# State-space stage of a macaron block: the first weighing of each chunk and the normalised rows move from VectorE to ScalarE

## Chip, cores and metric

One core of one Trainium2 chip. The metric is the device time in microseconds of one launch, the median of three runs. The engines are TensorE (PE in the profile), VectorE (DVE), ScalarE (ACT), GpSimd (POOL) and the DMA queue of SyncE (SP).

## What is computed

A block with 4096 tokens of width 256, all in float32. It has three stages: a mixture of experts, a state-space layer with its own feed-forward part, and the mixture of experts again with the same weights. Only the middle stage is touched:

```python
x = x + _L0_attn_ref(_layernorm(x), ...)
# inside, with h = rmsnorm(x, norm1_w):
z = in_proj(h) * sigmoid(gate_proj(h))                 # 512 channels
dt = softplus(z @ dt_w.T + dt_b)
B, C = split(z @ x_proj_w.T)                           # 16 states each
dA = exp(dt[..., None] * A);  dBz = (dt * z)[..., None] * B
h[l] = dA[l] * h[l-1] + dBz[l]                         # along the 4096 tokens, per channel and state
y = einsum('bldn,bln->bld', h, C) + z * Dp
x = residual + y @ out_proj.T
x = x + feed_forward(rmsnorm(x, ffn_norm_w))
```

## The kernel before

The function mamba does the middle stage. It cuts the tokens into 8 chunks of 512 (CHUNKS, CH), each of four groups of 128 tokens (CT). A chunk is 64 units (UNITS): state n = 0 to 15 times channel block k = 0 to 3. Each engine has its own hand-written program that goes through slots u = 0 to 63 of a chunk, and in each slot it issues its share of the scan for that unit, of the front of the next chunk (its layer norm, projections and softplus) and of the back of the chunk before (output projection, feed-forward). The table AT says in which slot each step of front and back is issued. Nothing is moved at run time: an engine takes its instructions in this order, and a wait stops all that is queued behind it on that engine.

For one unit, ScalarE makes dA (decay, L1132, one slot ahead, into one of two PSUM banks), GpSimd makes dB (input_of_scan, L1011, three slots ahead, four buffers), VectorE scans (L1384), TensorE transposes the states five slots later into one of two banks pH (states and turn, L1165), and VectorE adds them seven slots later to acc, weighed with C (weigh, L1399). For n = 0 there is nothing to add to yet, so units 0 to 3 of a chunk, in slots 7 to 10, use a multiplication that overwrites acc (L1396). It must first wait until TensorE has transposed the old acc of the chunk before (sum_turn in slots 5 to 8, L1231, semaphore s_yT). A bank pH is free for the transposes two units on once weigh has read it (states waits for s_acc).

The layer norm of the next chunk: bn_stats in slot 0 (L1314), bn_aggr and two small tensor_scalar in slot 1 (L1318, L1321, L1323), the power on GpSimd in slot 2 (L983), and in slot 3 four tensor_scalar of 128x256 on VectorE, subtract the mean and multiply by rstd, into hrow (L1330). TensorE transposes hrow in slot 14, ScalarE copies that to hT (L1055) and, in slot 20, scales the rows to yln (L1049). For the first chunk of all, the front runs by itself before any scan.

SyncE's queue brings the row of B for state n to all partitions (Bn, L932, two buffers). For n = 2 it then stores the finished rows of two chunks before, waits for that store, and loads xb (L940, L924); the row for n = 3 is queued behind these. The store waits for the second x2 on VectorE (L1360, slot 5).

Of the kernel before, what the change touches and what calls it, by code (L numbers as in the profile page):

```python
# [22 lines left out]
P = 128  # L23
T = 4096
D = 256
DC = D // P
# [73 lines left out]
def moe(nc, tag, src, dst, normed, slots, weights, fixed, const, W, s_fixed, later=()):  # L100
# [613 lines left out]
CT = CH // P  # L714
CHUNKS = T // CH
UNITS = N * EB
F_LAST = F - (FB - 1) * P

TURN_LAG, SUM_LAG, KEEP_LAG = 5, 7, 1


AT = {
    "statistics": 0, "variance": 1, "pow": 2, "layernorm": 3, "ratio": 4, "front_turn": 14, "hT": 14, "gate": (16, 20, 24, 29), "in": (18, 22, 26, 31),
    "gate_exp": (18, 22, 26, 31), "gate_ln": (19, 23, 27, 32), "gate_sigmoid": (20, 24, 28, 33),
    "z": (21, 25, 29, 32), "residual": 20, "C": 37, "C_copy": 39, "B": 33, "B_copy": 35,
    "dt": (35, 37, 40, 42, 45, 48, 50, 53), "dt_exp": (39, 44, 50, 55), "dt_log": (40, 46, 51, 56),
# [21 lines left out]
def mamba(nc, src, dst, b_rows, w, ffn, const, s_weights):  # L748
# [14 lines left out]
    with phase(nc) as new, ExitStack() as ctx:  # L763
# [36 lines left out]
        ve = sb("ve", [P, 2, CT])  # L800
        rstd = sb("rstd", [P, 2, CT])
        ratio = sb("ratio", [P, CT])
        sq = sb("sq", [P, D])
        ssq = sb("ssq", [P, CT])
        ms = sb("ms", [P, CT])
# [75 lines left out]
        s_state = sem("state")  # L881
        s_ht = sem("ht")
        s_acc = sem("acc")

        block = ctx.enter_context(nc.Block())

        def chunks(eng, slots):

# [143 lines left out]
        def _(act):  # L1032
# [7 lines left out]
            act.wait_ge(s_neg, 2)  # L1040

            def front(u, c, q, alone=False):
                if u == AT["residual"]:

                    if not isinstance(c, int) or c > 1:
                        act.wait_ge(s_xa, 2 * (c - 1))
                    act.wait_ge(s_ratio, c + 1)
                    for t in range(CT):
                        a.activation(yln[:, q, t, :], hrow[:, t, :], ACT.Copy, scale=ratio[:, t:t + 1]).then_inc(s_y, 1)  # L1049
                if u == AT["hT"]:  # L1050
                    for d in range(DC):
                        act.wait_ge(s_fullF[d], c * F_USES[d] + 1)

                        wait(act, s_fullF[0], c * F_USES[0])
                        a.activation(hT[:, d, :], pF[d][:, :], ACT.Copy, scale=w["norm1"][:, d:d + 1]).then_inc(s_hT, 1)  # L1055
                for b in range(EB):
                    n = c * EB + b
                    if u == AT["gate_exp"][b]:
                        act.wait_ge(s_fullF[1], c * F_USES[1] + 2 + b)

                        wait(act, s_z, n)
                        a.activation(eF[:, :], front_bank(1, b, alone)[:, :], ACT.Exp, scale=-1.0).then_inc(s_eF, 1)

                    if u == AT["gate_ln"][b]:
                        act.wait_ge(s_eF, n + 1)
                        a.activation(eF[:, :], eF[:, :], ACT.Ln, bias=1.0).then_inc(s_lnF, 1)
                    if u == AT["gate_sigmoid"][b]:
                        act.wait_ge(s_lnF, n + 1)
                        a.activation(eF[:, :], eF[:, :], ACT.Exp, scale=-1.0).then_inc(s_sigF, 1)
                    if u == AT["dt_exp"][b]:  # L1070
                        bank = DT_BANK[b]
                        act.wait_ge(s_fullF[bank], (c + 1) * F_USES[bank] - EB // 2 + b // 2 + 1)

                        wait(act, s_gain, n)
                        a.activation(ea[:, :], pF[bank][:, :], ACT.Abs, bias=w["dt_b"][:, b:b + 1]).then_inc(s_ea0, 1)
                        a.activation(dt[:, q, b, :], pF[bank][:, :], ACT.Relu, bias=w["dt_b"][:, b:b + 1]).then_inc(s_relu, 1)
                        act.wait_ge(s_ea0, n + 1)
                        a.activation(ea[:, :], ea[:, :], ACT.Exp, scale=-1.0).then_inc(s_ea, 1)
                    if u == AT["dt_log"][b]:
                        act.wait_ge(s_ea, n + 1)  # L1080
                        act.wait_ge(s_relu, n + 1)

                        wait(act, s_log, n)
                        a.activation(el[:, :], ea[:, :], ACT.Ln, bias=1.0).then_inc(s_el, 1)
                        wait(act, s_dt, n)
                        a.activation(eo[:, :], ea[:, :], ACT.Copy, bias=1.0).then_inc(s_eo, 1)
                if u == AT["B_copy"]:
                    act.wait_ge(s_fullF[0], (c + 1) * F_USES[0] - EB // 2 - 1)

                    wait(act, s_bt, 16 * c)  # L1090
                    wait(act, s_C, c)
                    a.activation(Bt[:, :], pF[0][0:2 * N, :], ACT.Copy).then_inc(s_Bt, 1)
# [33 lines left out]
            def decay(u, c, q):  # L1126
# [4 lines left out]
                wait(act, s_scan, U - A_BANKS + 1)  # L1131
                a.activation(dA[u % A_BANKS][:, :], dt[:, q, k, :], ACT.Exp, scale=negA[:, k * N + n:k * N + n + 1]).then_inc(s_dA, 1)  # L1132

            def keep_state(u, c):

                n, _, _, U = of(c, 0, u)
                act.wait_ge(s_scan, U + 1)
                a.activation(state[:, n, :], h[:, n % H_BUFS, :, CH - 1], ACT.Copy).then_inc(s_state, 1)

            def slots(c, q, has_front, has_back, has_end):  # L1140
                for u in range(UNITS):
# [2 lines left out]
                    kept = u - KEEP_LAG  # L1144
                    if kept % EB == EB - 1 and (kept >= 0 or has_back):
                        keep_state(kept, c)
                    if has_front:
                        front(u, c + 1, 1 - q)
                    if has_back:
# [10 lines left out]
        def _(pe):  # L1160
# [57 lines left out]
            def back(u, c, q, alone=False):  # L1218
                for t in range(CT):
                    if u == AT["sum_turn"][t]:  # L1220

                        pe.wait_ge(s_acc, UNITS * (c + 1) - CT + t + 1)
                        if t == 0:

                            wait(pe, s_x2, 2 * c)
# [43 lines left out]
            def states(v, c):  # L1269
# [1 line left out]
                n, t, _, V = of(c, 0, v)  # L1271
                pe.wait_ge(s_scan, V - t + EB)

                wait(pe, s_acc, V - HT_BANKS + 1)
                turn(pH[v % HT_BANKS], [h[:, n % H_BUFS, k, t * P:(t + 1) * P] for k in range(EB)]).then_inc(s_ht, 1)

            def slots(c, q, has_front, has_back, has_end):
# [27 lines left out]
        def _(dve):  # L1305
# [4 lines left out]
            def front(u, c, q, alone=False):  # L1310
# [4 lines left out]
                if u == AT["variance"]:  # L1315
# [5 lines left out]
                    v_.tensor_scalar(ve[:, 0, :], mv[:, :, 1], LN_EPS, None, ALU.add).then_inc(s_ve, 1)  # L1321

                    v_.tensor_scalar(ve[:, 1, :], mv[:, :, 1], 1.0 + RMS_EPS, RMS_EPS * LN_EPS, ALU.mult, ALU.add).then_inc(s_ve, 1)  # L1323
                if u == AT["layernorm"]:
                    dve.wait_ge(s_rstd, c + 1)

                    wait(dve, s_hT, DC * c)
                    wait(dve, s_y, CT * c)
                    for t in range(CT):
                        v_.tensor_scalar(hrow[:, t, :], xf[:, t, :], mv[:, t, 0:1], rstd[:, 1, t:t + 1],  # L1330
                                         ALU.subtract, ALU.mult).then_inc(s_ln, 1)
                for b in range(EB):
                    if u == AT["z"][b]:
                        dve.wait_ge(s_sigF, c * EB + b + 1)
# [52 lines left out]
            def weigh(v, c, q):  # L1387

                n, t, q, V = of(c, q, v)
                dve.wait_ge(s_ht, V + 1)  # L1390
                C_n = C[:, q, t, n:n + 1]
                if n == 0:

                    if not isinstance(c, int) or c > 0:
                        dve.wait_ge(s_yT, (c - 1) * CT + t + 1)
                    v_.tensor_scalar(acc[:, t, :], pH[v % HT_BANKS][:, :], C_n, None, ALU.mult).then_inc(s_acc, 1)  # L1396
                else:
                    dve.wait_ge(s_acc, V - CT + 1)
                    v_.scalar_tensor_tensor(acc[:, t, :], pH[v % HT_BANKS][:, :], C_n, acc[:, t, :],  # L1399
                                            op0=ALU.mult, op1=ALU.add).then_inc(s_acc, 1)  # L1400

            def slots(c, q, has_front, has_back, has_end):
                for u in range(UNITS):
# [106 lines left out]
```

## Time and profile before

| | us |
|---|---|
| median of 3 runs | 2608.53 (2608.06 to 2610.88) |
| the profiled execution, its own time | 2610.49 |
| its span in the profile | 2608.7 |
| VectorE busy over the span | 1490.8 (57%) |
| TensorE busy over the span | 2229.3 (85%) |
| ScalarE busy over the span | 890.6 (34%) |

The middle stage lies between about 650 and 1920 us of the span. In the two stages beside it VectorE is lightly used, so shares over the whole span say little on the stage that is changed; the rows below are therefore taken by chunk and by slot. An idle time stands in square brackets with the engine and the line that ended it. The starts of consecutive instructions on one engine show what a step takes in its queue: neighbouring instructions overlap by some 0.08 us, so durations alone count too much.

### The profile page before, as it was taken

To read this page: it belongs to the slowest core of one execution; us is meant where nothing else is said; L and a number is where in the kernel's file an instruction comes from. 1 tells how busy PE (TensorE), PEld (TensorE's weight loads), DVE (VectorE), ACT (ScalarE), POOL (GpSimd) and SP (SyncE) were. 2 spreads that over 40 slices of the span, in tenths; PEclk is the share of its full clock that TensorE was granted. 3 is DMA by queue.
4 is the path that set the end of the run, shared out by engine and by line. 5 is a ranking of instruction groups with operands and counts; after the bars stand their busy time and mean duration, and the time that the engine had idled before them with its cause. 6 is when DMAs were issued, how large, how long until landed. Compare 5 with 4: busy or idle time off the path is not lost. (4 is left out here: it accounts for less than half of the span.)

```text
span 2608.7 us, 31171 instructions
## 1 busy us (share of the span) xinstructions
PE 2229.3 (85%) x8348; PEld 1337.9 (51%) x8349; DVE 1490.8 (57%) x2206; ACT 890.6 (34%) x1615; POOL 1317.6 (51%) x1094
## 2 busy tenths in 40 slices
PE   7999999997566787878878787886787999999998
PEld 3565666664233535445454544544443565666665
DVE  5212222222499899998989999899925212222222
ACT  3111222221455563545556354554423111222221
POOL 1722444443268676675857667586401722444443
PEclk9999999999777798988979898897887999999999
DMA  5323222222111111011111111111005322222222
GB/s 189 122 78 108 44 44 44 44 45 38 58 44 42 35 27 53 29 45 36 28 53 29 53 29 46 26 29 48 21 18 189 122 78 67 44 44 44 44 44 34
DMA packets 94340, 144.72 MB, mean 55 GB/s; under 512 B 13808, under 2 KB 69808, under 8 KB 91792
## 3 DMA queue, kind: packets, MB, share of 16 engines
q1 hardware_dynamic: 62800, 105.87, 12.5%
q0 software_dynamic: 31424, 37.53, 8.9%
q8 instruction: 46, 0.75, 0.1%
q14 instruction: 70, 0.57, 0.1%
HBM read 102.70 MB, written 40.65 MB: 55 GB/s over the span
## 5 line engine op out<-in xcount | busy, mean ns | idle before, releaser
L1011 POOL TENSOR_TENSOR b_dB<-b_dtz,b_Bn 128x512 f32<-128x512 f32 x512 | 662.3, 1298 | 377.4 <-DVE b_h L1384 310.8
L1384 DVE TENSOR_TENSOR_SCAN b_h<-b_dA,b_state,b_dB 128x512 f32<-128x512 f32 x512 | 650.1, 1270 | 23.6 <-ACT b_dA L1132 17.8
L1165 PE MATMUL b_pH<-const,b_h 128*128 128x128 f32 x2048 | 366.1, 312 | 289.2 <-DVE b_acc L1399 243.5
L1165 PEld LDWEIGHTS b_pH<-const,b_h 128*128 128x128 f32 x2048 | 266.9, 159 | 474.3 <-issue 211.0
L1132 ACT ACTIVATE b_dA<-b_dt,b_negA 128x512 f32<-128x512 f32 x512 | 350.8, 688 | 415.7 <-DVE b_h L1384 413.3
L1399 DVE SCALAR_TENSOR_TENSOR b_acc<-b_pH,b_C,b_acc 128x512 f32<-128x512 f32 x480 | 349.9, 729 | 27.2 <-PE b_pH L1165 26.4
L320 POOL DMA_INDIRECT x<-a_ys,a_slot_ids x71 | 112.5, 1585 | 153.6 <-DVE a_ys L692 141.9
L320 POOL DMA_INDIRECT out<-c_ys,c_slot_ids x71 | 112.4, 1583 | 153.4 <-DVE c_ys L692 142.0
L661 DVE TENSOR_TENSOR c_hs<-c_sg,c_pU 128x512 f32<-128x512 f32 x71 | 48.8, 688 | 238.1 <-PE c_pU L455 238.1
L661 DVE TENSOR_TENSOR a_hs<-a_sg,a_pU 128x512 f32<-128x512 f32 x71 | 48.8, 688 | 236.6 <-PE a_pU L455 236.6
L312 POOL DMA_INDIRECT c_xs<-normed_c,c_slot_ids x71 | 69.4, 978 | 155.2 <-PE c_pX L446 154.1
L312 POOL DMA_INDIRECT a_xs<-normed_a,a_slot_ids x71 | 69.4, 978 | 153.5 <-PE a_pX L446 152.3
L455 PE MATMUL a_pG<-Wa,a_xT 128*128 x284 | 137.1, 605 | 0.9 <-DVE a_xT L655 0.7
L455 PE MATMUL c_pG<-Wc,c_xT 128*128 x284 | 137.0, 605 | 0.9 <-DVE c_xT L655 0.7
L464 PE MATMUL a_pY<-Wa,a_hT 128*128 x568 | 134.5, 380 | 0.8 <-ACT a_hT L372 0.8
L464 PE MATMUL c_pY<-Wc,c_hT 128*128 x568 | 134.5, 380 | 0.8 <-ACT c_hT L372 0.8
L455 PE MATMUL c_pU<-Wc,c_xT 128*128 x284 | 133.4, 592 | 0.0
L455 PE MATMUL a_pU<-Wa,a_xT 128*128 x284 | 133.4, 592 | 0.0
L372 ACT ACTIVATE c_hT<-c_pH 128x512 f32<-128x512 f32 x71 | 42.4, 597 | 247.7 <-PE c_pH L473 247.7
L372 ACT ACTIVATE a_hT<-a_pH 128x512 f32<-128x512 f32 x71 | 42.4, 597 | 247.7 <-PE a_pH L473 247.7
L1202 PE MATMUL b_pF<-b_z,w_dt_w 128*128 128x512 f32 x256 | 122.5, 606 | 0.4 <-DVE b_C L1344 0.4
L464 PEld LDWEIGHTS c_pY<-Wc,c_hT 128*128 128x128 f32 x568 | 102.5, 190 | 12.5 <-issue 1.5
(292 smaller groups left out, 3470.4 us busy)
## 6 DMA issues: line engine op xcount, KB each, us to landing
b_Bn<-b_rows SPq DMA_DIRECT2D x128, 256.0 KB, 3.3
Wa<-moe SPq DMA_DIRECT2D x9, 1536.0 KB, 7.5
Wc<-moe SPq DMA_DIRECT2D x9, 1536.0 KB, 7.2
a_x_all<-x SPq DMA_DIRECT2D x8, 512.0 KB, 8.3
normed_a<-a_xnb SPq DMA_DIRECT2D x8, 512.0 KB, 2.9
x<-a_ys SPq DMA_DIRECT2D x16, 256.0 KB, 2.2
b_xf<-x SPq DMA_DIRECT2D x8, 512.0 KB, 4.8
b_xb<-x SPq DMA_DIRECT2D x8, 512.0 KB
```

Of the source, the lines that this page charges most:

```text
L312: nc.gpsimd.indirect_dma_start(out=xs[:, i % 2, :], out_offset=None, in_=normed, in_offset=bass.IndirectOffsetOnAxis(ap=slot_ids[:, i:i + ...
L320: nc.gpsimd.indirect_dma_start(out=dst, out_offset=bass.IndirectOffsetOnAxis(ap=slot_ids[:, i:i + 1], axis=0), in_=ys[:, i % 2, :], in_off ...
L372: nc.scalar.activation(hT[:, :], pH[:, :], ACT.Copy).then_inc(Q["hT"], 1)
L455: last = nc.tensor.matmul(bank[:, :], xT[:, c * P:(c + 1) * P], expert(e, at + c * H, H), start=(c == 0), stop=(c == DC - 1))
L464: last = nc.tensor.matmul(pY[:, 0:D], hT[:, k * P:(k + 1) * P], expert(e, 2 * UP + k * D, D), start=(k == 0), stop=(k == HC - 1))
L661: nc.vector.tensor_tensor(hs[:, :], sg[:, :], pU[:, :], ALU.mult).then_inc(Q["h"], 1)
L1011: g.tensor_tensor(dB[:, u % B_BUFS, :], dtz[:, q, k, :], Bn[:, n % 2, :], ALU.mult).then_inc(s_dB, 1)
L1132: a.activation(dA[u % A_BANKS][:, :], dt[:, q, k, :], ACT.Exp, scale=negA[:, k * N + n:k * N + n + 1]).then_inc(s_dA, 1)
L1165: last = t_.transpose(bank[:, i * P:(i + 1) * P], part, ident)
L1202: last = t_.matmul(pF[DT_BANK[b]][:, :], w["dt_w"][:, d, b * P:(b + 1) * P], z[:, q, d, :], start=(d == 0), stop=(d == EB - 1))
L1384: v_.tensor_tensor_scan(h[:, n % H_BUFS, k, :], dA[u % A_BANKS][:, :], dB[:, u % B_BUFS, :], initial=state[:, n, k:k + 1], op0=ALU.mult, o ...
L1399: v_.scalar_tensor_tensor(acc[:, t, :], pH[v % HT_BANKS][:, :], C_n, acc[:, t, :], op0=ALU.mult, op1=ALU.add).then_inc(s_acc, 1)
```

## The change

ScalarE makes the four first weighings of each chunk (weigh_first, slots 7 to 10, an activation Copy with C as its scale, from pH to acc) and the four normalised rows (slot 5 instead of 3, activation Identity with scale rstd and bias nmr = -mean * rstd). VectorE makes nmr with one small scalar_tensor_tensor in slot 3. Two semaphores are new, first and nmr; s_acc now counts only the 60 weighings of a chunk that VectorE still makes, and the helper taken says for which of the two a reader of acc or pH waits. The diff, cut to its core:

```diff
--- before.py
+++ after.py
@@ -714,13 +714,14 @@
 CT = CH // P
 CHUNKS = T // CH
 UNITS = N * EB
+WEIGHED = UNITS - CT
 F_LAST = F - (FB - 1) * P
 
 TURN_LAG, SUM_LAG, KEEP_LAG = 5, 7, 1
 
 
 AT = {
-    "statistics": 0, "variance": 1, "pow": 2, "layernorm": 3, "ratio": 4, "front_turn": 14, "hT": 14, "gate": (16, 20, 24, 29), "in": (18, 22, 26, 31),
+    "statistics": 0, "variance": 1, "pow": 2, "shift": 3, "layernorm": 5, "ratio": 4, "front_turn": 14, "hT": 14, "gate": (16, 20, 24, 29), "in": (18, 22, 26, 31),
     "gate_exp": (18, 22, 26, 31), "gate_ln": (19, 23, 27, 32), "gate_sigmoid": (20, 24, 28, 33),
     "z": (21, 25, 29, 32), "residual": 20, "C": 37, "C_copy": 39, "B": 33, "B_copy": 35,
     "dt": (35, 37, 40, 42, 45, 48, 50, 53), "dt_exp": (39, 44, 50, 55), "dt_log": (40, 46, 51, 56),
@@ -800,6 +801,7 @@
         ve = sb("ve", [P, 2, CT])
         rstd = sb("rstd", [P, 2, CT])
         ratio = sb("ratio", [P, CT])
+        nmr = sb("nmr", [P, CT])
         sq = sb("sq", [P, D])
         ssq = sb("ssq", [P, CT])
         ms = sb("ms", [P, CT])
@@ -881,8 +883,20 @@
         s_state = sem("state")
         s_ht = sem("ht")
         s_acc = sem("acc")
+        s_first = sem("first")
+        s_nmr = sem("nmr")
 
         block = ctx.enter_context(nc.Block())
+
+        def taken(eng, v, c):
+
+
+            before = v // UNITS
+            v %= UNITS
+            if v < CT:
+                wait(eng, s_first, (c + before) * CT + v + 1)
+            else:
+                wait(eng, s_acc, (c + before) * WEIGHED + v - CT + 1)
 
         def chunks(eng, slots):
 
@@ -1040,6 +1054,14 @@
             act.wait_ge(s_neg, 2)
 
             def front(u, c, q, alone=False):
+                if u == AT["layernorm"]:
+                    act.wait_ge(s_fld, 16 * (c + 1))
+                    act.wait_ge(s_nmr, c + 1)
+
+                    wait(act, s_hT, DC * c)
+                    wait(act, s_y, CT * c)
+                    for t in range(CT):
+                        a.activation(hrow[:, t, :], xf[:, t, :], ACT.Identity, bias=nmr[:, t:t + 1], scale=rstd[:, 1, t:t + 1]).then_inc(s_ln, 1)
                 if u == AT["residual"]:
 
                     if not isinstance(c, int) or c > 1:
@@ -1131,6 +1153,14 @@
                 wait(act, s_scan, U - A_BANKS + 1)
                 a.activation(dA[u % A_BANKS][:, :], dt[:, q, k, :], ACT.Exp, scale=negA[:, k * N + n:k * N + n + 1]).then_inc(s_dA, 1)
 
+            def weigh_first(v, c, q):
+
+                act.wait_ge(s_ht, c * UNITS + v + 1)
+                act.wait_ge(s_C, c + 1)
+                if not isinstance(c, int) or c > 0:
+                    act.wait_ge(s_yT, (c - 1) * CT + v + 1)
+                a.activation(acc[:, v, :], pH[v % HT_BANKS][:, :], ACT.Copy, scale=C[:, q, v, 0:1]).then_inc(s_first, 1)
+
             def keep_state(u, c):
 
                 n, _, _, U = of(c, 0, u)
@@ -1144,6 +1174,8 @@
                     kept = u - KEEP_LAG
                     if kept % EB == EB - 1 and (kept >= 0 or has_back):
                         keep_state(kept, c)
+                    if 0 <= u - SUM_LAG < CT:
+                        weigh_first(u - SUM_LAG, c, q)
                     if has_front:
                         front(u, c + 1, 1 - q)
                     if has_back:
@@ -1219,7 +1251,7 @@
                 for t in range(CT):
                     if u == AT["sum_turn"][t]:
 
-                        pe.wait_ge(s_acc, UNITS * (c + 1) - CT + t + 1)
+                        pe.wait_ge(s_acc, WEIGHED * (c + 1) - CT + t + 1)
                         if t == 0:
 
                             wait(pe, s_x2, 2 * c)
@@ -1271,7 +1303,8 @@
                 n, t, _, V = of(c, 0, v)
                 pe.wait_ge(s_scan, V - t + EB)
 
-                wait(pe, s_acc, V - HT_BANKS + 1)
+                if v >= HT_BANKS or not isinstance(c, int) or c > 0:
+                    taken(pe, v - HT_BANKS, c)
                 turn(pH[v % HT_BANKS], [h[:, n % H_BUFS, k, t * P:(t + 1) * P] for k in range(EB)]).then_inc(s_ht, 1)
 
             def slots(c, q, has_front, has_back, has_end):
@@ -1321,14 +1354,11 @@
                     v_.tensor_scalar(ve[:, 0, :], mv[:, :, 1], LN_EPS, None, ALU.add).then_inc(s_ve, 1)
 
                     v_.tensor_scalar(ve[:, 1, :], mv[:, :, 1], 1.0 + RMS_EPS, RMS_EPS * LN_EPS, ALU.mult, ALU.add).then_inc(s_ve, 1)
-                if u == AT["layernorm"]:
+                if u == AT["shift"]:
                     dve.wait_ge(s_rstd, c + 1)
 
-                    wait(dve, s_hT, DC * c)
-                    wait(dve, s_y, CT * c)
-                    for t in range(CT):
-                        v_.tensor_scalar(hrow[:, t, :], xf[:, t, :], mv[:, t, 0:1], rstd[:, 1, t:t + 1],
-                                         ALU.subtract, ALU.mult).then_inc(s_ln, 1)
+                    wait(dve, s_ln, CT * c)
+                    v_.scalar_tensor_tensor(nmr[:, :], mv[:, :, 0], -1.0, rstd[:, 1, :], op0=ALU.mult, op1=ALU.mult).then_inc(s_nmr, 1)
                 for b in range(EB):
                     if u == AT["z"][b]:
                         dve.wait_ge(s_sigF, c * EB + b + 1)
@@ -1387,17 +1417,12 @@
             def weigh(v, c, q):
 
                 n, t, q, V = of(c, q, v)
+                if n == 0:
+                    return
                 dve.wait_ge(s_ht, V + 1)
-                C_n = C[:, q, t, n:n + 1]
-                if n == 0:
-
-                    if not isinstance(c, int) or c > 0:
-                        dve.wait_ge(s_yT, (c - 1) * CT + t + 1)
-                    v_.tensor_scalar(acc[:, t, :], pH[v % HT_BANKS][:, :], C_n, None, ALU.mult).then_inc(s_acc, 1)
-                else:
-                    dve.wait_ge(s_acc, V - CT + 1)
-                    v_.scalar_tensor_tensor(acc[:, t, :], pH[v % HT_BANKS][:, :], C_n, acc[:, t, :],
-                                            op0=ALU.mult, op1=ALU.add).then_inc(s_acc, 1)
+                taken(dve, v - CT, c)
+                v_.scalar_tensor_tensor(acc[:, t, :], pH[v % HT_BANKS][:, :], C[:, q, t, n:n + 1], acc[:, t, :],
+                                        op0=ALU.mult, op1=ALU.add).then_inc(s_acc, 1)
 
             def slots(c, q, has_front, has_back, has_end):
                 for u in range(UNITS):
```

## Rows read from the trace of the kernel before

**Rows 1.** The page: busy times.
```profile
PE 2229.3 (85%) x8348; PEld 1337.9 (51%) x8349; DVE 1490.8 (57%) x2206; ACT 890.6 (34%) x1615; POOL 1317.6 (51%) x1094
```

**Rows 2.** Windows: PE, PEld, DVE, ACT, POOL busy, granted clock, DMA share, GB/s.
```profile
1608.00:1760.00 152.00, 120.68 (x498) 74.12 (x497) 140.55 (x164) 81.26 (x153) 103.05 (x81) 0.89 0.13 36
1760.00:1906.00 146.00, 103.64 (x441) 70.85 (x442) 127.57 (x149) 54.04 (x102) 72.41 (x58) 0.81 0.13 38
...
1004.00:1006.00 2.00, 2.00 (x11) 1.64 (x10) 2.00 (x4) 0.86 (x3) 1.44 (x2) 0.50 0.13 44
```

**Rows 3.** Groups by line, 700 to 1860 us: busy, mean ns | idle before, releaser.
```profile
L1384 DVE TENSOR_TENSOR_SCAN b_h<-b_dA,b_state,b_dB 128x512 f32<-128x512 f32 x501 | 636.2, 1270 | 23.6 <-ACT b_dA L1132 17.8 <-POOL b_dB L1011 3.6 <-DVE b_stats L1314 1.4
...
L1132 ACT ACTIVATE b_dA<-b_dt,b_negA 128x512 f32<-128x512 f32 x502 | 344.1, 688 | 406.8 <-DVE b_h L1384 404.4 <-DVE b_dt L915 2.1
L1399 DVE SCALAR_TENSOR_TENSOR b_acc<-b_pH,b_C,b_acc 128x512 f32<-128x512 f32 x461 | 336.1, 729 | 24.2 <-PE b_pH L1165 23.4
...
L1055 ACT ACTIVATE b_hT<-b_pF,w_norm 128x512 f32<-128x512 f32 x14 | 9.6, 688 | 32.2 <-PE b_pF L1165 32.2
```

**Rows 4.** Timeline of chunk 2, slots 1 to 4: start, us, instruction.
```profile
992.09 0.17 DVE L1321 TENSOR_SCALAR b_ve<-b_mv 128x4 f32<-128x4 f32 x1
...
994.20 1.27 DVE L1384 TENSOR_TENSOR_SCAN b_h<-b_dA,b_state,b_dB 128x512 f32<-128x512 f32 x1
...
995.55 1.27 POOL L1011 TENSOR_TENSOR b_dB<-b_dtz,b_Bn 128x512 f32<-128x512 f32 x1 [0.26 <-DVE b_h L1384]
996.04 1.91 DVE L1330 TENSOR_SCALAR b_hrow<-b_xf,b_mv,b_rstd 128x256 f32<-128x256 f32 x4
...
997.87 1.27 DVE L1384 TENSOR_TENSOR_SCAN b_h<-b_dA,b_state,b_dB 128x512 f32<-128x512 f32 x1
```

**Rows 5.** Timeline of chunk 3: the first of its four rows alone.
```profile
1148.90 0.94 DVE L1330 TENSOR_SCALAR b_hrow<-b_xf,b_mv,b_rstd 128x256 f32<-128x256 f32 x1
```

**Rows 6.** Timelines around two of the 32 L1341: VectorE, then GpSimd beside the second.
```profile
1103.09 0.74 DVE L1341 SCALAR_TENSOR_TENSOR b_eo<-b_eo,b_ea 128x512 f32<-128x512 f32 x1
...
1116.55 1.35 DVE L1341 SCALAR_TENSOR_TENSOR b_eo<-b_eo,b_ea 128x512 f32<-128x512 f32 x1
...
1116.09 1.26 POOL L1011 TENSOR_TENSOR b_dB<-b_dtz,b_Bn 128x512 f32<-128x512 f32 x1
```

**Rows 7.** Timeline of chunk 2, slots 5 to 12 (second x2, first weighing, sums, dB, scans).
```profile
1000.90 0.65 DVE L1360 TENSOR_TENSOR b_xb<-b_xb,b_pK 128x512 f32<-128x512 f32 x1
...
1003.97 1.27 DVE L1384 TENSOR_TENSOR_SCAN b_h<-b_dA,b_state,b_dB 128x512 f32<-128x512 f32 x1
...
1005.16 0.72 DVE L1396 TENSOR_SCALAR b_acc<-b_pH,b_C 128x512 f32<-128x512 f32 x1
...
1005.50 0.63 PE L1231 MATMUL b_pF<-const,b_acc 128*128 128x128 f32 x2
...
1005.80 1.27 DVE L1384 TENSOR_TENSOR_SCAN b_h<-b_dA,b_state,b_dB 128x512 f32<-128x512 f32 x1
...
1008.48 0.38 PE L1231 MATMUL b_pF<-const,b_acc 128*128 128x128 f32 x2
...
1009.71 4.94 POOL L1011 TENSOR_TENSOR b_dB<-b_dtz,b_Bn 128x512 f32<-128x512 f32 x4 [3.12 <-DMA b_Bn<-b_rows]
...
1014.45 1.27 DVE L1384 TENSOR_TENSOR_SCAN b_h<-b_dA,b_state,b_dB 128x512 f32<-128x512 f32 x1
```

**Rows 8.** Timeline of chunk 0: normalised rows, then four scans with nothing between them.
```profile
714.23 2.74 DVE L1330 TENSOR_SCALAR b_hrow<-b_xf,b_mv,b_rstd 128x256 f32<-128x256 f32 x4
...
716.89 4.79 DVE L1384 TENSOR_TENSOR_SCAN b_h<-b_dA,b_state,b_dB 128x512 f32<-128x512 f32 x4
```

**Rows 9.** Timeline of the first front, by itself.
```profile
657.71 1.38 DVE L1330 TENSOR_SCALAR b_hrow<-b_xf,b_mv,b_rstd 128x256 f32<-128x256 f32 x4 [1.87 <-POOL b_rstd L983]
...
666.94 1.69 ACT L1049 ACTIVATE b_yln<-b_hrow,b_ratio 128x256 f32<-128x256 f32 x4
```

**Rows 10.** Timeline of chunk 2, slot 16: the scan behind ScalarE's copy of hT.
```profile
1025.81 1.28 DVE L1384 TENSOR_TENSOR_SCAN b_h<-b_dA,b_state,b_dB 128x512 f32<-128x512 f32 x1 [2.63 <-ACT b_dA L1132]
```

## The prediction

> **What bounds the kernel now.** I read the page first, but only for where not to look: over the whole span TensorE is busiest [rows 1], and that share comes mostly from the two expert stages, where VectorE has little to do. The change lies in the middle stage, so I read windows by chunk. In chunk 6 (1608 to 1760 us) VectorE is busy 140.55 of 152 us, 92%, TensorE 79%, ScalarE 53% and GpSimd 68% [rows 2]. Then I asked who waits for whom: of the 406.8 us that ScalarE sits idle before its decays, 404.4 are put down to the scan on VectorE, while VectorE itself waits only 23.6 us before the scans and 24.2 before the weighings in the whole stage [rows 3]. VectorE's queue sets the time, chunk after chunk. What leaves that queue shortens the stage by its step in the queue, unless another engine's answer then comes too late. So the work is to find what each slot's scan would wait for once VectorE is earlier.
>
> **The normalised rows, slot 3.** In chunk 2 the scan of slot 3 starts at 994.20 and that of slot 4 at 997.87: 3.67 us [rows 4]. A slot with one scan and one weighing takes 1005.80 - 1003.97 = 1.83 [rows 7]. So the four instructions cost 1.84 us of VectorE's queue and go.
>
> In their place comes nmr, 128x4 from two SBUF tiles. No such instruction is in the trace. From below: a tensor_scalar of that size takes 0.17 us [rows 4], some 0.1 in the queue. From above: an instruction can be held by GpSimd. The first of the four rows alone took 0.94 in chunk 3 [rows 5], where the four together took 1.38 with GpSimd all but idle [rows 9]; and a 128x512 scalar_tensor_tensor of two SBUF tiles takes 0.74 at 1103.09 but 1.35 at 1116.55, where it met a GpSimd product that had begun at 1116.09 and ended at 1117.35 [rows 6]. At nmr's place the same kind of product runs from 995.55 to 996.82, and nmr would start at 996.04 [rows 4]. Held to 996.82 it costs 0.78 and its own 0.1, so up to 0.95. I take 0.85, since the held row is the same kind of instruction, with the same partner, at about the same phase (0.46 us in there, 0.49 here). The place yields 1.84 - 0.85 = 1.0 us a chunk; without the hold 1.7.
>
> The Trainium skill bears on this: "SBUF — State Buffer", section "Who interferes with whom", says that VectorE with two SBUF inputs and a GpSimd instruction that reads SBUF exclude each other for the whole instruction. By that rule the hold comes in every chunk, by the 0.17 us row it does not, and the total would be 2583 or 2578; rows 6 bear the rule out, so it is my forecast's side.
>
> On ScalarE, four activations of 128x256 with one scale from SBUF take 1.69 us together [rows 9]; with a bias from SBUF as well I allow 1.7 to 2.2 as my bound (half of the 128x512 activation with scale, 0.69 [rows 3], is the least one could take, a whole one the most, times four: 1.4 to 2.8). They come behind the decay for scan 6 and ahead of that for scan 7. Scan 4 ends, decay 6 takes 0.7, the rows 2, decay 7 another 0.7: 3.4 us after the end of scan 4. Scan 7 starts 1003.97 - 999.14 = 4.83 after it in chunk 2 [rows 4, 7]. So they are hidden with 1.4 us left, and hrow is not read before slot 14. If this cover were gone, each us beyond it would be one of scan 7. In chunk 0 it is partly gone: there are no weighings before slot 7, four scans follow each other at (4.79 - 1.28) / 3 = 1.17 us [rows 8], scan 7 would start 2.4 us after the end of scan 4, and waits about 1.0.
>
> **The four first weighings, slots 7 to 10.** Each is worth the difference between a slot with it and one without, 1.83 - 1.17 = 0.66 [rows 7, 8], though the instruction lasts 0.72 [rows 7]. Four make 2.64 us a chunk, in all eight chunks.
>
> The added wait: ScalarE now waits for a bank pH and for TensorE's sum turn t (s_yT) before first weighing t, with the decay for scan u + 2 queued behind it; that scan waits for the decay, and TensorE's next transposes wait for the bank. A weighing from PSUM to SBUF on ScalarE costs 0.69, as the nearest row (hT, PSUM to SBUF with a scale) [rows 3]. I walked the four slots in chunk 2, TensorE at the low clock of 0.50 [rows 2], with scan 7 left at 1003.97: sum turn 1 ends 1006.1 [rows 7], the first weighing of it 6.9, decay 10 at 7.6; scan 10 could start at 1003.97 + 3 x 1.17 = 1007.5, so it waits 0.1. The next sum turn ends 7.8, weighing 8.5, decay 11 at 9.2, needed at 9.4. The last sum turn, 1008.48 + 0.38 = 1008.9 [rows 7], is needed by the first z update in slot 10 at 8.8. So some 0.25 us a chunk go back; 0 if TensorE is faster there, 1.0 if each step of the chain is 0.25 later. I take 2.64 - 0.25 = 2.4.
>
> **The transfer of B's row behind the store.** It hangs on the second x2 at 1000.90, which keeps its distance to the slots after it: GpSimd waits for it and starts dB of unit 12 at 1009.71, done 1.27 later, 10.1 us behind x2. Scan 12 stands 1014.45 - 1000.90 = 13.55 behind it [rows 7] and comes to 11.15. That leaves 1.0 us, and it is the next thing that is late. Store, load and row are the same transfers at the same places, so I cost it at nothing while those 1.0 us last.
>
> **The rest.** In the first front there is nothing to hide behind: four rows on VectorE from 657.71 take 1.38 [rows 9]; now nmr and then ScalarE, about 2 us. 0.6 us are lost, once (0.4 to 1.5). The stall before scan 16, 2.63 us behind ScalarE's hT copies, which wait for TensorE's turns [rows 10], keeps its size: TensorE is idle before it and follows VectorE. The new counts of s_acc and the other waits name the same events; they cost nothing.
>
> **The sum.** Chunks 1 to 6: 6 x (1.0 + 2.4) = 20.4. Chunk 7 has no next front: 2.4. Chunk 0: its rows stand for 716.89 - 714.23 = 2.66 [rows 8], less 0.95 for nmr and 1.0 for scan 7's wait, and 2.4: 3.1. Less 0.6 at the start: 25.3 us. The profiled execution, 2610.49, would become 2585.2; it lies 2 us above the median of the runs, 2608.53, which becomes 2583.2.
>
> **The rivals.**
> (a) nmr isn't held and the chain through ScalarE adds nothing: 6 x (1.7 + 2.64) + 2.64 + 2.66 - 0.1 - 1.0 + 2.64 - 0.4 = 32.5, to 2576. If in slots 14 to 16 the clock were also at its high level, the turns (0.63 a pair low, 0.38 high [rows 7]) would cut some 1 us of the 2.63 in seven chunks: 2569. For it: the pause of TensorE beside the rows gets shorter. Against: VectorE's queue in slots 11 to 14 is as it was, and it makes TensorE's pauses there.
> (b) B's row is late. If it lands 2 us later with the slots closed up, 1.0 is covered and 1.0 is lost in each of the chunks 2 to 7: 6, to 2589. If all of the weighings' gain goes there, 6 x 2.4 = 14.4, to 2598: freed time that hides only a transfer. For it: GpSimd waits 3.12 us for this row now. Against: its issue and its neighbours are unchanged.
> (c) Slower: the handover becomes one serial loop. A slot would then be transposes (1.1 at the low clock), sum turn (1.3), first weighing (0.7) and decay (0.7), 3.8 us against 1.83 now; four of them lose 7.9 us a chunk against 1.0 won at nmr, 6.9 x 7 or about 50 us: 2658. It decides from a slot average of 1.83 + 1.0 / 4 = 2.1 us in slots 7 to 10. Against: the banks are two, and TensorE puts sum turn t ahead of the next transposes, so two steps of the loop always overlap.
> (d) Little happens since the ScalarE steps push other late work: within 5 us of now, 2606. There is no row for it; ScalarE is busy half the time.
>
> **How the numbers follow.** Forecast 0.62, (a) 0.14, (b) 0.16, (c) 0.03, (d) 0.05. The likeliest is 2583. The forecast's own range takes nmr at 0.1 to 0.95 and the chain at 0 to 1.0 a chunk, 2577 to 2589; the range for 8 in 10 goes into (a) and (b): 2574 to 2592. A measurement of this kernel can tell about 0.2%, 5.2 us, from no change. Faster by more: forecast, (a) and nearly all of (b), 0.92; the same 0.04; slower 0.04, from (c) and a little of (d).
>
> **What would show it.** In the timeline of a steady chunk: nmr with 0.9 to 1.0 us, not 0.2, and scan 4 2.7 us after scan 3; the four scans of slots 7 to 10 at 1.2 us with one wait for dA of 0.1 to 0.3; dB of unit 12 ending before scan 12 starts, with no wait for POOL there; a chunk 3.4 us shorter than 152 to 153. ScalarE busy should grow by 40 us, VectorE's shrink by 33 to 41. The prediction is wrong if nmr is short, if waits for POOL L1011 stand before scan 12, or if slots 11 and later change their length.

## The result and the profile after

The changed kernel takes 2584.72 us (2584.03 to 2586.49, 6 runs) against 2608.99 us beside it (2603.59 to 2614.67, 6 runs): a ratio of 0.9907, 95% interval 0.9894 to 0.992. The forecast was 2583.0 with a range of 2574 to 2592. The profiled execution took 2584.41 us, its span 2582.6, where the one before had 2610.49 and 2608.7.

The page's head and VectorE's and ScalarE's groups, 700 to 1840 us, answer to [rows 1, 3]:

```profile
PE 2216.3 (86%) x8348; PEld 1328.8 (51%) x8349; DVE 1459.2 (57%) x2150; ACT 922.8 (36%) x1679; POOL 1315.2 (51%) x1094
```

```profile
L1414 DVE TENSOR_TENSOR_SCAN b_h<-b_dA,b_state,b_dB 128x512 f32<-128x512 f32 x504 | 637.9, 1270 | 25.5 <-ACT b_dA L1154 19.3 <-POOL b_dB L1025 4.0 <-DVE b_stats L1347 1.4
...
L1162 ACT ACTIVATE b_acc<-b_pH,b_C 128x512 f32<-128x512 f32 x32 | 21.6, 674 | 1.1 <-PE b_pF L1263 0.9
...
L1064 ACT ACTIVATE b_hrow<-b_xf,b_nmr,b_rstd 128x256 f32<-128x256 f32 x28 | 14.4, 585 | 0.0
```

VectorE lost 31.6 us of busy time and waits before its scans hardly more than it did: 25.5 us against 23.6. One first weighing is 0.67 us on ScalarE, one normalised row 0.585. The timeline of chunk 2, slots 3 to 12, answers to [rows 4, 7]. Its start is some 6 us earlier in the span, so only distances compare:

```profile
988.31 1.27 DVE L1414 TENSOR_TENSOR_SCAN b_h<-b_dA,b_state,b_dB 128x512 f32<-128x512 f32 x1
...
989.66 1.27 POOL L1025 TENSOR_TENSOR b_dB<-b_dtz,b_Bn 128x512 f32<-128x512 f32 x1 [0.26 <-DVE b_h L1414]
990.14 0.81 DVE L1361 SCALAR_TENSOR_TENSOR b_nmr<-b_mv,b_rstd 128x4 f32<-128x4 f32 x1
...
990.88 1.27 DVE L1414 TENSOR_TENSOR_SCAN b_h<-b_dA,b_state,b_dB 128x512 f32<-128x512 f32 x1
...
992.81 2.06 ACT L1064 ACTIVATE b_hrow<-b_xf,b_nmr,b_rstd 128x256 f32<-128x256 f32 x4
...
993.90 0.65 DVE L1390 TENSOR_TENSOR b_xb<-b_xb,b_pK 128x512 f32<-128x512 f32 x1
...
994.78 0.67 ACT L1154 ACTIVATE b_dA<-b_dt,b_negA 128x512 f32<-128x512 f32 x1
...
996.98 4.79 DVE L1414 TENSOR_TENSOR_SCAN b_h<-b_dA,b_state,b_dB 128x512 f32<-128x512 f32 x4
...
1002.66 4.94 POOL L1025 TENSOR_TENSOR b_dB<-b_dtz,b_Bn 128x512 f32<-128x512 f32 x4 [3.07 <-DMA b_Bn<-b_rows]
...
1004.83 1.27 DVE L1414 TENSOR_TENSOR_SCAN b_h<-b_dA,b_state,b_dB 128x512 f32<-128x512 f32 x1
```

Two places give the gain. Scan 3 to scan 4 is 990.88 - 988.31 = 2.57 us, before 3.67 [rows 4]: 1.10 less. nmr takes 0.81 though it handles four numbers a partition: it begins at 990.14, in the middle of a GpSimd product that ends at 990.93. And scans 7 to 10 stand in one row of four, 1.17 apart, with no wait; from the second x2 to scan 12 it is 1004.83 - 993.90 = 10.93 us, before 13.55 [rows 7]: 2.62 less.

I read the start of every one of the 512 scans from both timelines, and took for each chunk how much shorter the way from its scan 0 was:

| chunk | to scan 4 | to scan 12 | to scan 28 | to scan 40 | to scan 63 |
|---|---|---|---|---|---|
| 0 | 2.05 | 3.59 | 3.59 | 3.59 | 3.62 |
| 1 | 1.09 | 3.65 | 3.54 | 3.50 | 3.51 |
| 2 | 1.08 | 3.71 | 3.51 | 5.42 | 5.42 |
| 3 | 1.16 | 3.79 | 4.08 | 2.27 | 2.26 |
| 4 | 1.09 | 3.72 | 3.27 | 3.25 | 3.25 |
| 5 | 1.11 | 3.74 | 3.23 | 3.22 | 3.22 |
| 6 | 1.09 | 3.65 | 3.48 | 3.38 | 3.40 |
| 7 | -0.06 | 2.58 | 2.93 | 3.13 | 3.13 |

To scan 12 the chunks gain 28.4 us in all, from scan 0 of the first to scan 63 of the last 27.4. The stage's first scan comes 1.23 later (707.16 against 705.93): 0.5 of it lies in the stage before, 0.7 in the first front. That leaves 26.1, the difference of the spans. The medians differ by 24.3; the six times of before spread over 11 us.

The two odd chunks, 2 and 3, differ in slots where the diff changes nothing. Windows of slots 28 to 32 and 32 to 36 (PE, PEld, DVE, ACT, POOL busy, granted clock, DMA share, GB/s), of chunk 2 and chunk 3 of the kernel before:

```profile
1053.98:1061.91 7.93, 5.96 (x19) 2.91 (x18) 7.93 (x11) 3.82 (x8) 5.10 (x5) 0.80 0.11 33
1061.91:1075.25 13.34, 10.54 (x33) 4.47 (x32) 9.32 (x12) 5.64 (x11) 5.09 (x5) 0.88 0.06 20
...
1207.22:1215.15 7.93, 5.96 (x23) 3.13 (x22) 7.93 (x10) 3.94 (x8) 5.10 (x5) 1.00 0.11 33
1215.15:1226.80 11.65, 8.85 (x29) 3.94 (x28) 9.33 (x13) 5.49 (x10) 5.10 (x5) 0.85 0.07 23
```

and of the changed kernel, chunk 2 and then chunk 3:

```profile
1044.56:1052.50 7.94, 5.91 (x23) 3.13 (x22) 7.94 (x11) 3.89 (x8) 5.10 (x5) 1.00 0.10 33
1052.50:1064.14 11.64, 8.84 (x29) 3.93 (x28) 9.32 (x13) 5.49 (x10) 5.09 (x5) 0.85 0.10 23
```

```profile
1191.82:1199.75 7.93, 5.90 (x19) 2.96 (x18) 7.93 (x10) 3.47 (x8) 5.09 (x5) 0.78 0.15 33
1199.75:1213.09 13.34, 10.54 (x33) 4.49 (x32) 9.33 (x12) 5.95 (x11) 5.08 (x5) 0.88 0.09 20
```

Where the granted clock stayed at its high level in slots 28 to 32, the next four slots of these chunks take 11.65 us; where it fell for part of them, 13.34. Either kernel has two chunks of the slow kind among chunks 1 to 6, 2 and 5 before and 3 and 5 after; the traces of the experiments below have none to three. A second swing of the same size lies in slots 36 to 40: in chunks 1 to 6 of all twelve traces they take 11.0 to 11.3 us where the mean granted clock of slots 32 to 36 was 0.85 to 0.89, and 9.5 to 9.6 where it was 1.00, which happens in no chunk of these two kernels. What sets off either swing, and whether a change can move it, is not shown. Such swings of 1.7 us a chunk can't be told from an effect by the total alone; in the experiments I therefore read the slots beside the time.

### The profile page after: what moved, and what is told of

Its sections match the earlier page's. It is cut to its first block and busy times, and to the rows that moved or that the text cites. A ratio compares the mean times of both kernels' runs of the same rounds, so it can differ in the third digit from the quotient of the medians.

```text
span 2582.6 us, 31215 instructions
## 1 busy us (share of the span) xinstructions
PE 2216.3 (86%) x8348; PEld 1328.8 (51%) x8349; DVE 1459.2 (57%) x2150; ACT 922.8 (36%) x1679; POOL 1315.2 (51%) x1094
## 5 line engine op out<-in xcount | busy, mean ns | idle before, releaser
L1414 DVE TENSOR_TENSOR_SCAN b_h<-b_dA,b_state,b_dB 128x512 f32<-128x512 f32 x512 | 648.0, 1270 | 25.5 <-ACT b_dA L1154 19.3
L1197 PE MATMUL b_pH<-const,b_h 128*128 128x128 f32 x2048 | 358.7, 307 | 273.5 <-DVE b_acc L1424 244.3
L1197 PEld LDWEIGHTS b_pH<-const,b_h 128*128 128x128 f32 x2048 | 261.7, 156 | 456.0 <-issue 184.1
```

Source lines behind the costliest of these rows:

```text
L1197: last = t_.transpose(bank[:, i * P:(i + 1) * P], part, ident)
L1414: v_.tensor_tensor_scan(h[:, n % H_BUFS, k, :], dA[u % A_BANKS][:, :], dB[:, u % B_BUFS, :], initial=state[:, n, k:k + 1], op0=ALU.mult, o ...
```

## Experiments

Line numbers differ a little between the kernels; the names of the tiles don't. "Changed" is the kernel after, and an edit is shown against it unless said otherwise. Lines in parentheses stand for code left out. The slots are those of the profiled execution, the times medians of four runs or more.

### The two halves by themselves

The weighings alone: the rows are VectorE's again.

```diff
-    "shift": 3, "layernorm": 5,
+    "layernorm": 3,
-    (ScalarE's four Identity activations, VectorE's nmr)
+    (VectorE's four tensor_scalar of the kernel before, in slot 3)
```

> Only the four first weighings of each chunk are on ScalarE; the normalised rows are made by VectorE in slot 3 as before. Theory (VectorE's queue is the bound and TensorE's and ScalarE's answers come in time): each chunk loses 2.62 us between slot 6 and slot 12, as in the changed kernel, 8 x 2.6 = 21 us, less what a few later slots give back: 2587 to 2590, and no wait of a scan for dA in slots 7 to 10. Rival (the weighings pay only together with the rows, since ScalarE and TensorE need the earlier start): under 1.8 us a chunk, 2595 or more.

Measured: 2593.18 us (2590.24 to 2595.47), ratio 0.9935 (0.9919 to 0.9952). That is outside what either theory gave. By slots, chunks 0, 1, 2 and 7 gained 2.57 to 2.63 from slot 6 to slot 12, as the theory has it, and no scan of slots 7 to 10 waits for dA; chunks 3 to 6 gained only 2.0 to 2.4. Behind slot 12 this trace has three chunks of the slow kind, 4, 5 and 6, one more than the kernel before. In chunk 3 scan 12 stands still, and it stands for B's row (timeline of this kernel):

```profile
1146.20 0.66 DVE L1383 TENSOR_TENSOR b_xb<-b_xb,b_pK 128x512 f32<-128x512 f32 x1
...
1156.34 4.95 POOL L1023 TENSOR_TENSOR b_dB<-b_dtz,b_Bn 128x512 f32<-128x512 f32 x4 [4.43 <-DMA b_Bn<-b_rows]
...
1157.79 1.28 DVE L1407 TENSOR_TENSOR_SCAN b_h<-b_dA,b_state,b_dB 128x512 f32<-128x512 f32 x1 [0.58 <-issue]
```

The product for unit 12 begins 10.14 us behind the second x2 instead of 8.2 to 8.8, and the scan 1.45 after it. In chunk 4 (and, for 0.15 and 0.22 us, in 5 and 6) the first z update waits for TensorE's last sum turn instead, whose predecessors took 0.64 a pair at a granted clock of 0.50; the last took 0.38. Ahead of these turns TensorE stands idle for 1.52 and 1.78 us, in most chunks of the changed kernel for 1.8 only; that this pause is why the clock is low for longer is not shown:

```profile
1305.05 0.64 PE L1253 MATMUL b_pF<-const,b_acc 128*128 128x128 f32 x2
...
1306.60 0.38 PE L1253 MATMUL b_pF<-const,b_acc 128*128 128x128 f32 x2
...
1307.02 0.75 DVE L1373 SCALAR_TENSOR_TENSOR b_z<-b_z,w_Dp,b_pF 128x512 f32<-128x512 f32 x1 [0.35 <-PE b_pF L1253]
```

So both covers that the prediction called thin can fail, each for some tenths of a us. The rows alone are the other half (against the kernel before):

```diff
-    "layernorm": 3,
+    "shift": 3, "layernorm": 5,
+    (ScalarE's four Identity activations, VectorE's nmr; weigh stays as before)
```

> Only the normalised rows are on ScalarE, with nmr on VectorE in slot 3; the first weighings stay on VectorE. Theory: 1.1 us in each of chunks 1 to 6, about 2 in chunk 0 (with weighings in slots 7 to 10 scan 7 still waits about 1.0 for dA), 0.7 lost in the first front: about 7.5 us, 2599 to 2603. nmr takes 0.8 us in the loop and 0.16 in the first front. Rival (the rows' 1.84 us are freed whole and nmr's length only overlaps the scan): 11 us or more, 2597 or less.

Measured: 2601.87 us (2599.68 to 2602.26), ratio 0.9973 (0.9961 to 0.9986). Chunks 1 to 6 gained 1.09 to 1.11 to slot 12 (1.15 in chunk 3), chunk 0 1.11, with the wait of 1.1 before scan 7, less than the 2 I gave it: of its 2.19 at slot 4 half went there. nmr's median was 0.812 us. The halves save 15.7 and 7.0 us, together 22.7 of the change's 24.3. To scan 12, where the clock's later swings don't reach, they gained 18.9 and 7.7 us over the eight chunks, together 26.6 of 28.4; the weighings' failing covers are most of what is missing.

### What holds nmr

```diff
                     scan(u, c, q)
+                    if has_front and u == AT["shift"]:
+                        shift(c + 1)          # the wait for rstd and nmr, taken out of front
                     if has_end and u < END:
```

> As the changed kernel, but nmr is issued right behind the scan of slot 3, ahead of the weighing, when GpSimd has ended one product and not begun the next. Theory (nmr is held by a GpSimd product that began before it): nmr takes 0.16 to 0.2 us instead of 0.81, scan 4 starts 1.9 to 2.0 us after scan 3 instead of 2.57, 0.6 us less in each of 7 chunks: 4 us, about 2580.5. Rival (the 0.81 us is the instruction's own in the loop: its strided read, or its wait for rstd): nmr stays at 0.8, the time at 2584 to 2585.

Measured: 2581.77 us (2577.45 to 2581.82), ratio 0.9894 (0.9878 to 0.9911). The same instruction with the same inputs, chunk 4 of this kernel:

```profile
1281.44 1.26 POOL L1025 TENSOR_TENSOR b_dB<-b_dtz,b_Bn 128x512 f32<-128x512 f32 x1
1281.61 1.27 DVE L1415 TENSOR_TENSOR_SCAN b_h<-b_dA,b_state,b_dB 128x512 f32<-128x512 f32 x1
...
1282.80 0.14 DVE L1375 SCALAR_TENSOR_TENSOR b_nmr<-b_mv,b_rstd 128x4 f32<-128x4 f32 x1
1282.86 0.74 DVE L1425 SCALAR_TENSOR_TENSOR b_acc<-b_pH,b_C,b_acc 128x512 f32<-128x512 f32 x1
...
1282.96 1.27 POOL L1025 TENSOR_TENSOR b_dB<-b_dtz,b_Bn 128x512 f32<-128x512 f32 x1 [0.26 <-DVE b_h L1415]
...
1283.52 1.27 DVE L1415 TENSOR_TENSOR_SCAN b_h<-b_dA,b_state,b_dB 128x512 f32<-128x512 f32 x1
```

It takes 0.14 us instead of 0.81 and sits in the gap between two GpSimd products; scan 4 starts 1283.52 - 1281.61 = 1.91 after scan 3. The length was not the instruction's own: the rival falls, as does a wait for rstd, since nmr now stands earlier. The other traces say the same: wherever nmr begins well inside a product it ends 0.02 us behind it, after 0.81 us when it began 0.48 into it, after 0.68 when 0.60 (chunk 0 of the changed kernel), after 1.22 when 0.07, in chunk 0 of the rows alone (of the two products below the first ends at 716.23, nmr at 716.25):

```profile
714.97 2.49 POOL L1013 TENSOR_TENSOR b_dB<-b_dtz,b_Bn 128x512 f32<-128x512 f32 x2
715.03 1.22 DVE L1338 SCALAR_TENSOR_TENSOR b_nmr<-b_mv,b_rstd 128x4 f32<-128x4 f32 x1 [0.39 <-POOL b_rstd L985]
```

Every steady chunk whose scan 3 came on time (1, 4 and 5) gained 1.75 to 1.77 to slot 4 against 1.1. The total moved by 3 us, and these are not the 4 us of the theory. In chunks 2, 3 and 6 scan 3 came about 1.0 late and in chunk 7 by 0.5, in chunk 2 behind a weighing that waited 1.01 for TensorE; of the chunks 2 to 7, these three are the ones in which the granted clock was 0.50 through the 4 us ahead of scan 0 (0.68 or more in the others, and in all six of the changed kernel). So the eight chunks together stood only 0.2 us better at scan 12 than in the changed kernel. The profiled execution (2577.45; the other three took 2581.74 to 2581.82) gained its 7 us elsewhere, most in slots 36 to 40 of chunks 1 to 3. The slots 32 to 36 and 36 to 40 of chunk 1, here and then in the changed kernel:

```profile
903.50:915.25 11.75, 8.81 (x33) 3.75 (x31) 9.33 (x12) 5.49 (x10) 5.09 (x5) 1.00 0.10 23
915.25:924.76 9.51, 9.51 (x40) 5.13 (x40) 8.88 (x13) 5.39 (x10) 5.90 (x5) 1.00 0.09 31
```

```profile
904.67:916.42 11.75, 8.81 (x30) 3.72 (x29) 9.32 (x12) 5.49 (x10) 5.09 (x5) 0.85 0.09 24
916.42:927.61 11.19, 11.19 (x44) 5.42 (x43) 9.13 (x13) 5.38 (x10) 5.88 (x5) 1.00 0.10 26
```

What holds nmr is shown; that moving it makes the kernel 3 us faster for that reason is not.

### How much ScalarE can take in slot 5

```diff
+                    for t in range(CT):
+                        a.activation(twice[:, t, :], xf[:, t, :], ACT.Identity, bias=nmr[:, t:t + 1], scale=rstd[:, 1, t:t + 1])
                     for t in range(CT):
                         a.activation(hrow[:, t, :], ...)
```

> As the changed kernel, but ScalarE makes the four normalised rows twice in slot 5, first into a tile that nobody reads. It puts 2.0 us more ahead of the decay for scan 7. Theory (1.4 to 1.5 us of cover there in a steady chunk, none in chunk 0): 0.5 us lost in each of chunks 1 to 6, 2.0 in chunk 0 and 2.0 in the first front: about 7 us, 2590 to 2593, with a wait of some 0.5 for dA before scan 7. Rival (ScalarE has no cover there, every us counts): 14 to 16 us, 2599 or more. Other rival (all hidden in the loop): 4 us, 2588 or less.

Measured: 2590.84 us (2588.95 to 2591.73), inside the theory's 2590 to 2593. Scan 7 waits, in each of chunks 2 to 6:

```profile
1001.89 2.06 ACT L1065 ACTIVATE b_twice<-b_xf,b_nmr,b_rstd 128x256 f32<-128x256 f32 x4
...
1003.86 2.06 ACT L1067 ACTIVATE b_hrow<-b_xf,b_nmr,b_rstd 128x256 f32<-128x256 f32 x4
...
1006.53 3.63 DVE L1417 TENSOR_TENSOR_SCAN b_h<-b_dA,b_state,b_dB 128x512 f32<-128x512 f32 x3 [0.40 <-ACT b_dA L1157]
```

1.97 us more in ScalarE's queue cost 0.5 a chunk where there is an x2 in slot 5, and 1.1 in chunk 1, where there is none; 2.0 in chunk 0. The first front became 3.1 us longer, not 2.0. So there were 1.5 us to spare, and 0.9 in chunk 1, and beyond that each us counts.

### B's row behind the store

```diff
                     spread_B(c, n)
-                    if n == 2:
+                    if n == 3:
                         if store:
                             store_rows(c - 2)
```

> As the changed kernel, but SyncE's queue brings B's row for n = 3 ahead of the store of finished rows and the load of xb (both go behind it). In the changed kernel GpSimd begins dB of unit 12 8.2 to 8.8 us behind the second x2, after a wait of 3 us for this row, and scan 12 stands 10.92 behind x2; the product takes 1.27, so the row had 0.9 us to spare there. Theory (the transfer is hidden, only just): GpSimd's wait for B's row goes and the time does not move: 2583 to 2586. Rival (the row's wait is on the path in the changed kernel): 6 x 0.5 us or more, below 2582.

Measured: 2584.64 us (2583.77 to 2585.91), the changed kernel's time. GpSimd's wait for the row is gone from all chunks, and scan 12 stands where it stood, 10.92 behind x2. The 17.4 us that GpSimd spent on this wait in the changed kernel cost nothing. The opposite edit, one more load ahead of the row:

```diff
                         if xb_load:
                             load(xb[:, :, :], c - 1, s_bld)
+                            load(late[:, :, :], c, s_late)
```

> The changed kernel with one more load of 512 KB ahead of B's row for n = 3, into a tile that nobody reads. It puts the row 2 to 2.7 us later. Theory (0.9 us to spare, then each us counts): scan 12 waits for dB by 1.1 to 1.8 us in chunks 2 to 7 and by less in chunk 1 (no store there): 7 to 11 us, 2591 to 2596. Rival (GpSimd's four buffers cover it): 2587 or less. Before the change the same load would have had 3.5 us to spare and cost nothing.

Measured: 2586.28 us (2585.07 to 2589.21), 1.6 us and not 7 to 11: by the total alone the rival's "2587 or less". The load made the row later by 1.5 to 1.8 us in chunks 2 to 5 and by 2.5 in chunk 6, not by 2 to 2.7. Behind the second x2 the products for unit 12 of chunks 2 to 6 began 10.52, 10.09, 10.33, 10.05 and 11.31 us, and scan 12 stood at 11.97, 11.54, 11.78, 11.50 and 12.67: always 1.36 to 1.45 more. Against 10.92 to 10.99 in the changed kernel each lost 0.6 to 1.7, chunk 7 (product at 9.74, scan at 11.09) 0.2; chunk 2, below (x2 at 995.62), lost 1.05:

```profile
1006.14 4.94 POOL L1028 TENSOR_TENSOR b_dB<-b_dtz,b_Bn 128x512 f32<-128x512 f32 x4 [4.82 <-DMA b_Bn<-b_rows]
...
1007.59 1.28 DVE L1417 TENSOR_TENSOR_SCAN b_h<-b_dA,b_state,b_dB 128x512 f32<-128x512 f32 x1 [0.96 <-issue]
```

The place behaves as the theory has it: a row that lets the product begin later than 10.92 - 1.45 = 9.5 us behind x2 is paid one to one. The changed kernel's 8.2 to 8.8 leave 0.7 us. The losses of chunks 2 to 6 sum to 4.8 us. The profiled execution, the slowest of the four at 2589.21, is longer than the changed kernel's by as much, but not for these losses alone: scan 3 of chunk 6 came 1.0 late, and of the later slots some were shorter (chunk 5 by 3.4 us behind slot 28) and some longer (chunk 0 by 1.5). The median shows a third of the 4.8, so the total alone would have misled.

With the weighings alone and the row ahead of the store:

> Only the first weighings on ScalarE (rows on VectorE as before), and B's row for n = 3 ahead of the store. With the weighings alone one chunk of six showed scan 12 standing 0.58 us for dB after a late row, and three lost 0.2 to 0.45 us in slots 10 to 12 with TensorE's sums at the low clock. Theory: the stand for dB goes, the losses with the low clock stay, the time moves by 1 us or less, 2591 to 2594. Rival (all of the shortfall against 21 us was the row): 2590 or less.

Measured: 2590.66 us (2587.75 to 2592.15), 2.5 us below the weighings alone. All eight chunks now gain 2.5 to 2.6 from slot 6 to slot 12. The stand for dB is gone as expected; the losses in chunks 4 and 5 went too, which I had put down to TensorE's clock and expected to stay. The traces say that they were no loss to the row: with the weighings alone the first z update of chunks 4, 5 and 6 waited 0.35, 0.15 and 0.22 us for TensorE's last sum turn, and the granted clock came back from 0.50 to 1.00 only 22.3 to 22.9 us behind scan 0; here it did so by 21.8 in every chunk, and no z update waits. So the clock's phase decided on them. Whether the row's order moved that phase is not shown, and the total lies between the two theories.

### The stall that the change does not touch

```diff
-"front_turn": 14, "hT": 14,
+"front_turn": 14, "hT": 15,
```

> The changed kernel with ScalarE's copies of hT issued in slot 15 instead of 14, so that the decay for scan 16 stands ahead of them. Theory (scan 16's wait of 2.4 to 2.6 us for dA in each of 7 chunks is made by the order in ScalarE's queue alone): the wait shrinks or goes; up to 7 x 2.4 = 17 us less, 2568 to 2578. Rival (TensorE's gate product in slot 16 needs hT, and the wait moves to a later scan): within 5 us of 2584.7.

Measured: 2581.67 us (2580.26 to 2584.72), 3 us less than changed, as the rival's "within 5 us". The wait of scan 16 for dA, 2.57 us in chunk 2, is gone, and scan 17 waits 0.55 in its place. Counted from scan 12, chunks 0 to 6 stood 2.5 to 3.0 us better at scan 16. By scan 20 that was gone again, to between -0.5 and 0.7 in chunks 1 to 6; 1.8 were left in chunk 0. VectorE's waits for TensorE's states rose from 26.3 to 35.4 us in the stage (who waited for whom, changed kernel, then this one):

```profile
DVE b_acc L1424 <- PE b_pH L1197: 26.3, 29, 2.7
DVE b_h L1414 <- ACT b_dA L1154: 19.3, 8, 2.9
```

```profile
DVE b_acc L1424 <- PE b_pH L1197: 35.4, 37, 2.7
...
DVE b_h L1414 <- ACT b_dA L1154: 5.0, 8, 1.0
```

So the wait moved to TensorE's work behind slot 14, and ScalarE's order had only hidden it. At slot 28 the eight chunks together stood 1.5 us better than in the changed kernel. The profiled execution ended 4.2 us below the changed kernel's; most of what it has beyond the 1.5 lies in chunks 3 and 5, which are of the slow kind in the changed kernel and not here.

### Together

nmr behind the scan with the row ahead, and then with the hT copies in slot 15 as well.

> The changed kernel with nmr right behind the scan of slot 3 and B's row ahead of the store. With nmr moved alone each steady chunk was 0.65 us shorter in slot 3. Theory: the two don't touch, nmr 0.14 us, no wait for B's row, 2579 to 2582. Rival (the shorter slots 3 to 12 make the row the bound, which then goes): 2577 or less.

Measured: 2579.78 us (2576.64 to 2582.03), ratio 0.9888 (0.9871 to 0.9905); slot by slot it is the kernel with nmr moved, within 0.1 us up to slot 12, late scans 3 of chunks 2, 3 and 6 included.

> The changed kernel with nmr right behind the scan of slot 3, B's row for n = 3 ahead of the store, and the hT copies in slot 15. Alone they gave 3 to 5 us, 0 and about 3 by the medians. If they add: 2575 to 2579. If the earlier slot 3 and the later hT meet in the same TensorE queue, where the waits of VectorE for TensorE rose from 23 to 35 us with the hT copies moved: 2579 to 2582.

Measured: 2575.95 us (2572.6 to 2577.03), ratio 0.988 (0.9863 to 0.9896): 8.8 us below the changed kernel and the fastest of all. The waits for TensorE's states stayed at 33.7 us. By the medians the gains add: 4.9 us for nmr and the row (2579.78), and 3.8 more for the copies, which by themselves gave 3.0. The slots don't bear that sum out: the 2.5 to 3.0 us that the copies give at scan 16 were back to 0.3 or less at scan 20 in chunks 1 to 5, and what this trace has beyond the one with nmr and the row lies mostly in chunks 6 (2.3) and 7 (1.0), where scan 3 was not late and no chunk is of the slow kind. That this kernel is the fastest is measured; which of the three edits makes it so is not shown.

## Why the prediction was right, and where a term was off

- **What bounds.** VectorE's queue, step for step. In a chunk whose covers held the halves gave 2.6 and 1.1 us, the differences of their slots (4 x 0.66, and 1.84 less nmr's 0.74), and not the 4 x 0.72 or 4 x 0.57 us of their durations.
- **nmr held.** Forecast 0.85 us a chunk, measured 2.57 - 1.83 = 0.74, between 0.1 and 0.95. It lasted 0.81, not the 0.9 to 1.0 given as its sign: its own 0.1 did not come on top of the hold. A forecast from the instruction's size would have been 4 to 5 us too low. The Trainium skill ("SBUF — State Buffer", "Who interferes with whom") says that VectorE with two SBUF inputs and a GpSimd instruction that reads SBUF exclude each other, and I had drawn on it to weigh the two bounds. This trace agrees, with 0.81 us beside a running product and 0.14 between two.
- **The chain through ScalarE.** Forecast 0.25 us a chunk, measured none in the changed kernel. I had taken TensorE at the low clock up to 1008; in the closed-up slots its pairs took 0.63 only until 998 and 0.38 from then on. In the weighings alone, where they took 0.64 for longer, the z update of chunk 4 waited 0.35. This and nmr are why a steady chunk gave 3.7 us and not 3.4 to slot 12.
- **Chunk 0.** Scan 7 waited 0.98 for dA; 1.0 was forecast. The chunk gave 3.6, forecast 3.1; nmr cost 0.60 there and not 0.95.
- **The first front.** From the load of xf to the first scan 0.7 us more, forecast 0.6.
- **B's row.** Forecast to have 1.0 us to spare; it had 0.7, since from the product's beginning to the scan it is 1.45 us and not 1.27, and since scan 12 stood at 10.92 and not at 11.15. With the weighings alone, and with one more load, it was late.
- **Rows on ScalarE.** 2.06 us, within 1.7 to 2.2; cover 1.5 in a steady chunk in place of 1.4.
- **The sum.** 25.3 forecast, 26.1 in the profiled execution, 24.3 by medians. Part of this nearness is luck. To scan 12 the chunks gained 28.4 where the terms of the sum make 25.9; that 1.0 went back behind scan 12 and 0.5 in the stage ahead was in no term, and the swings of chunks 2 and 3, 1.7 us each, happened to cancel.
- **What missed.** I wrote that ScalarE's busy time would grow by 40 us and VectorE's shrink by 33 to 41. They moved by 32.2 and 31.6: overlapping instructions are counted once, so a queue step, not a duration, is what a busy sum loses. That slots 11 and later keep their length held to within 0.6 us in most chunks, apart from the swings.

## What to carry to other kernels

Price a step that leaves the bounding engine by the distance between the starts around it, with and without it, and then walk the slots that close up and ask of each wait how much it had to spare; here B's row had 0.7 us, the decay for scan 7 had 1.5, and the same decay in chunk 0 none. A tiny instruction can take a big one's time where an instruction of a neighbour engine holds it, and its place in the order decides: put it where the neighbour rests. Where a total can swing by several us for another reason, compare the starts of a repeated instruction slot by slot, and believe a small gain of the total only where the slots show it too.

## What the runs showed of the hardware that was not expected

A 128x4 scalar_tensor_tensor of two SBUF tiles takes 0.13 to 0.14 us between two GpSimd products, 0.16 in the first front with GpSimd idle, and 0.80 to 0.82 when it begins 0.48 us inside one, whose end it outlasts by 0.02. The transfer that spreads B's row let its product begin 8.1 to 10.1 us behind the same event in kernels that queue the same transfers, so 2 us of jitter belong to such a cover. And four slots of one chunk take 11.65 or 13.34 us according to whether TensorE's granted clock was 1.00 or about 0.8 in the four slots ahead, and the four after them 9.6 or 11.2 according to whether it was 1.00 or 0.85 in these.
